# A four-layer graph network kernel: pooling product in two fp32r terms, bias rows loaded repeated, one semaphore per weight block, new instruction order

### What is the reference?

```python
x = layernorm(x + L0(x))   # L0: o = masked 8-head attention(x; w_qkv) @ w_proj + b_proj; o + layernorm(o)*gamma + beta
x = layernorm(x + L1(x))   # L1: masked 8-head attention with bq, bk, bv, then @ Wo + bo
x = layernorm(x + L2(x))   # L2: (norm_adj @ x) @ weight + bias
x = layernorm(x + L3(x))   # L3: A = adj @ x; C = adj @ x + b[node]
                           #     pre[o,i,n] = A[o,n] + (C - A)[o,i]; max over n of relu(pre)
```

### What was edited?

- `pool_product` takes two fp32r products, one with the rounded input (`pool_hi`, written by a new ScalarE cast) and one with the rest (`pool_lo`, written by a new GpSimd subtraction), in place of one fp32 product. `adj_T` becomes fp32r.
- Each of the five bias rows is loaded by a DMA that repeats it on all 128 partitions. `spread_rows` on TensorE and `save_rows` on ScalarE go; GpSimd adds two of the rows (`add_b_last`), and VectorE adds the folded bias to its row (`save_folded`, which was a ScalarE copy).
- The weight blocks k and v of layer A have a semaphore each; both used to wait for both.
- The steps -3 to 2 are written out for each engine; the repeated step starts at unit 3. Step, last units and first units have a new order on PE, ACT, DVE and POOL.
- The result of a unit is stored with a lag of 6 steps, not 5.

```diff
-STORE_LAG = 5
+STORE_LAG = 6
-        adj_T = sb("adj_T", [P, P])
+        adj_T = sb("adj_T", [P, P], F32R)
+        pool_hi = sb("pool_hi", [P, NB, D], F32R)
+        pool_lo = sb("pool_lo", [P, NB, D], F32R)
         def row(name):
-            return a[name].rearrange("(o d) -> o d", o=1)
+            return a[name].rearrange("(o d) -> o d", o=1).to_broadcast([P, D])
-            for n, (name, loads) in enumerate((("q_A", 1), ("kv_A", 2), ("kv_A", 2)))
+            for n, (name, loads) in enumerate((("q_A", 1), ("k_A", 1), ("v_A", 1)))
-        steps = range(-3, last_unit - 1)
+        steps = range(3, last_unit - 1)
-            def spread_rows():
-
-                pe.wait_ge(ones_ready, 1)
-                to, done = take_bank("rows_A", 0)
-                mm(to[:], ones[:], bias_row(0, 2), start=True, stop=True).then_inc(done, 1)
-                to, done = take_bank("rows_B", 0)
-                mm(to[:, 0:D], ones[:], bias_row(0), start=True, stop=False)
-                mm(to[:, 0:D], ones[:], bias_row(2), start=False, stop=True)
-                mm(to[:, D:], ones[:], bias_row(3), start=True, stop=True).then_inc(done, 1)
             def pool_product(u, part=0):
                 p = units[u][1]
-                pe.wait_ge(normed["C"], p + 1 + part)
+                pe.wait_ge(pool_hi_ready, p + 1 + part)
                 to, done = take_bank("pool", u, part)
                 cols = columns(u, part, D)
-                mm(to[:, cols], adj_T[:], flat(x_in("D", p))[:, cols], start=True, stop=True).then_inc(done, 1)
-
+                mm(to[:, cols], adj_T[:], flat(pool_hi)[:, cols], start=True, stop=False)
+                pe.wait_ge(pool_lo_ready, p + 1 + part)
+                mm(to[:, cols], adj_T[:], flat(pool_lo)[:, cols], start=False, stop=True).then_inc(done, 1)
+            transpose_input(0)
+            project(0, 0, "q")
+            project(0, 1, "k")
+            score_mask(0)
+            score(0, 0)
+            score(0, 2)
+            score(0, 1)
+            score(0, 3)
+            spread_columns()
+            transpose_input(1)
+            project_v(0)
...
             load_x(1)
-            for dst, src in const_loads:
+            for dst, src in column_loads:
                 sp.dma_start(dst, src).then_inc(const_loaded, 16)
+            for dst, name, of in row_loads[:3]:
+                sp.dma_start(dst[:], row(name)).then_inc(rows_loaded[of], 16)
             for src, dst, _, _, name, _ in weight_blocks[BLOCKS_A:]:
                 sp.dma_start(dst, src).then_inc(weights_loaded[name], 16)
+            for dst, name, of in row_loads[3:]:
+                sp.dma_start(dst[:], row(name)).then_inc(rows_loaded[of], 16)
...
+            def save_pool_hi(u, part=0):
+
+                p, cols = units[u][1], columns(u, part, D)
+                act.wait_ge(normed["C"], p + 1 + part)
+                if p:
+                    act.wait_ge(*filled("pool", unit_of["B", p - 1]))
+                    act.wait_ge(pool_lo_ready, p)
+                nc.scalar.copy(flat(pool_hi)[:, cols], flat(x_in("D", p))[:, cols]).then_inc(pool_hi_ready, 1)
+            def save_pool_lo(u, part=0):
+
+                p, cols = units[u][1], columns(u, part, D)
+                pool.wait_ge(pool_hi_ready, p + 1 + part)
+                tt(flat(pool_lo)[:, cols], flat(x_in("D", p))[:, cols], flat(pool_hi)[:, cols].bitcast(F32), ALU.subtract
+                   ).then_inc(pool_lo_ready, 1)
```

More of the change, by code:

```diff
@@ L167, in gnn_kernel @@
         const_loaded = sem("const_loaded")
-        weights_loaded = {name: sem(f"weights_loaded_{name}") for name in ("q_A", "kv_A", "out_A", "B", "conv")}
+        weights_loaded = {name: sem(f"weights_loaded_{name}") for name in ("q_A", "k_A", "v_A", "out_A", "B", "conv")}
         weights_hi = sem("weights_hi")
@@ L176, in gnn_kernel @@
         setup_pow = sem("setup_pow")
-        ones_ready = sem("ones_ready")
+        rows_loaded = {name: sem(f"rows_loaded_{name}") for name in ("A", "last", "attn", "conv")}
+        b_last_ready = sem("b_last_ready")
         x_loaded = [sem(f"x_loaded{n}") for n in range(2)]
@@ L261, in gnn_kernel @@
         out_dram = out.rearrange("(n b) t d -> n t b d", b=NB)
[L263 to L264 removed]
+        column_loads = [
             (column_rows[n:n + size], a[name].rearrange("(c p) -> c p", p=P))
@@ L267, in gnn_kernel @@
         ]
-        def bias_row(first, end=None):
-            return bias_rows[:, first * D:(end or first + 1) * D]
+        row_loads = [(b_proj, "L0_gnn_b_proj", "A"), (b_last, "L0_gnn_ln_beta", "last"), (gamma, "L0_gnn_ln_gamma", "A"),
+                     (b_attn, "L1_gnn_bo", "attn"), (b_conv, "L2_gnn_bias", "conv")]
         w_qkv = chunked("L0_gnn_w_qkv")
@@ new lines, in _ @@
+            probs_transpose(0, 1)
+            transpose_input(2)
+            score_mask(1)
+            probs_transpose(0, 0)
+            score(1, 0)
+            score(1, 1)
+            score(1, 2)
+            probs_transpose(0, 2)
+            score(1, 3)
+            probs_transpose(0, 3)
+            values(0)
+            project_v(1)
+            output(0)
+            project(2, 0, "q")
+            fold_bias()
+            project(2, 1, "k")
+            probs_transpose(1, 1)
+            score_mask(2)
@@ L494, in step @@
+            probs_transpose(1, 0)
+            score(2, 1)
+            probs_transpose(1, 2)
+            probs_transpose(1, 3)
+            score(2, 2)
+            score(2, 0)
+            score(2, 3)
+            values(1)
+            transpose_input(3)
+            project_v(2)
+            output(1)
             def step(u):
-                if is_unit(u, "B"): project(u, 0, "q")
+                if is_unit(u - 3, "B"): convolve(u - 3)
                 if is_unit(u - 2, "B"): output(u - 2)
-                if is_unit(u, "B"): project_v(u)
@@ L501, in step @@
+                if is_unit(u + 1, "A"): transpose_input(u + 1)
+                if is_unit(u, "A"): score(u, 0)
+                if is_unit(u, "A"): score(u, 2)
+                if is_unit(u - 1, "B"): probs_transpose(u - 1, 2)
+                if is_unit(u - 1, "A"): probs_transpose(u - 1, 1)
+                if is_unit(u, "A"): score(u, 1)
+                if is_unit(u, "B"): score_mask(u)
                 if is_unit(u - 1, "A"): probs_transpose(u - 1, 0)
-                if is_unit(u, "B"): score_mask(u)
+                if is_unit(u, "A"): score(u, 3)
@@ L555, in _ @@
             score(last_unit, 2)
+            probs_transpose(last_unit - 2, 3)
             score(last_unit, 1)
             score(last_unit, 3)
-            mix(last_unit - 2)
-            project_v(last_unit - 1)
-            project_v(last_unit)
-            pool_product(last_unit - 4)
[L562 to L570, removed]
+            values(last_unit - 2)
+            project_v(last_unit)
+            output(last_unit - 2)
+            probs_transpose(last_unit - 1, 0)
+            probs_transpose(last_unit - 1, 1)
+            probs_transpose(last_unit - 1, 2)
+            probs_transpose(last_unit - 1, 3)
+            values(last_unit - 1)
+            mix(last_unit - 2)
+            output(last_unit - 1)
+            convolve(last_unit - 2)
+            probs_transpose(last_unit, 1)
+            probs_transpose(last_unit, 3)
+            probs_transpose(last_unit, 0)
+            pool_product(last_unit - 4)
+            mix(last_unit - 1)
             values(last_unit)
-            probs_transpose(last_unit, 3)
             probs_transpose(last_unit, 2)
-            pool_product(last_unit - 2)
+            convolve(last_unit - 1)
             output(last_unit)
             values(last_unit, 1)
-            mix(last_unit - 1)
+            pool_product(last_unit - 2)
             output(last_unit, 1)
-            convolve(last_unit - 1)
+            mix(last_unit)
+            pool_product(last_unit - 1)
+            convolve(last_unit)
             mix(last_unit, 1)
-            mix(last_unit)
-            convolve(last_unit)
-            pool_product(last_unit - 1)
             convolve(last_unit, 1)
@@ L718, in save_pooled @@
                                ).then_inc(emptied_sem("pool", u, part), 1)
+            input_hi(0)
             split_weights(0, 1)
-            def step(u):
+            split_weights(1, 2)
+            split_weights(2, 3)
+            save_q(0)
+            save_k(0)
+            split_weights(3, 4)
+            save_columns()
+            exps(0, 0, 1)
+            input_hi(1)
+            exps(0, 0, 2)
+            exps(0, 0, 0)
+            exps(0, 0, 3)
+            save_v(0)
+            exps(0, 1, 1)
@@ new lines, in _ @@
+            exps(0, 1, 2)
+            exps(0, 1, 0)
+            exps(0, 1, 3)
+            save_q(1)
+            save_k(1)
+            input_hi(2)
+            save_probs(0, 1)
+            save_probs(0, 0)
+            save_probs(0, 2)
+            save_probs(0, 3)
+            exps(1, 0, 1)
+            heads_hi(0)
+            exps(1, 0, 2)
```

(146 more changed lines are left out.)

337 lines of the change are left out of this document (139 added, 198 removed).

### Where does the old version spend its time?

One profiled execution on the slowest core, in us unless ns is written; L12 is line 12 of the kernel. 1 busy time (PEld: TensorE's weight loads), 2 busy tenths in 40 slices (PEclk: granted clock), 3 DMA queues, 4 the chain that ended last, 5 costly groups with the idle time before them and its releaser, 6 DMA issues.

```text
span 251.7 us, 6603 instructions; the slowest of 8 cores (245.8 to 251.7 us)
## 1 busy us (share of the span) xinstructions
PE 226.9 (90%) x2379; PEld 190.6 (76%) x2379; DVE 199.1 (79%) x509; ACT 191.4 (76%) x722; POOL 139.3 (55%) x150
## 2 busy tenths in 40 slices
PE   7599999999899999999999999999999899787630
PEld 3488897788698989798979898888877688666410
DVE  0417168897977798889979996999788987898985
ACT  3328798899798979798979988897969697952330
POOL 1002807364729373917396558746695438974663
PEclk9998899999999999999999999999999999999975
DMA  6920110100010001000100100010001000011012
GB/s 144 240 86 4 42 44 1 44 0 4 0 44 3 0 4 47 0 3 0 44 0 4 46 0 3 0 44 0 5 3 42 3 0 3 3 42 44 0 42 83
DMA packets 7015, 7.04 MB, mean 28 GB/s; under 512 B 444, under 2 KB 6984, under 8 KB 6984
## 3 DMA queue, kind: packets, MB, share of 16 engines
q1 hardware_dynamic: 6984, 6.63, 8.9%
HBM read 4.53 MB, written 2.10 MB: 26 GB/s over the span
## 4 chain that ended last, share of the span: by engine, by line
PE 64%; DVE 12%; ACT 8%; POOL 6%; issue 4%; DMA 3%; SPq 1%; POOLq 0%; DVEq 0%
PE ring L354 15%; PE ring L400 9%; PE ring L425 9%; PE ring L367 7%; PE scores L390 6%; PE ring L413 5%; ACT probs L669 4%; PE scores L378 4%; POOL probs L1181 4%; DMA stage_A<-in_L_gnn_w_qkv 3%; PE ring L491 3%; PE ring L337 2%; PE ring L472 2%; ACT pT L676 1%; DVE neg_max L883 1%
## 5 line engine op out<-in xcount | busy, mean ns | idle before, releaser
L669 ACT ACTIVATE probs<-scores,neg_max 128x128 f32<-128x128 f32 x256 | 94.3, 442 | 8.7 <-DVE neg_max L883 8.7
L1181 POOL TENSOR_TENSOR probs<-probs,inv_denom 128x512 f32<-128x512 f32 x64 | 65.4, 1042 | 51.8 <-DVE inv_denom L889 51.8
L669 ACT ACTIVATION_READ_ACCUMULATOR probs<-scores,neg_max 128x1 f32 x256 | 71.6, 280 | 0.0
L883 DVE TENSOR_REDUCE neg_max<-scores 128x4 f32<-128x512 f32 x64 | 41.0, 681 | 9.3 <-PE scores L390 9.3
L676 ACT COPY pT<-ring 128x512 f32<-128x512 f32 x64 | 35.8, 620 | 9.1 <-PE ring L400 9.0
L400 PE MATMUL ring<-ident,probs 128*128 128x128 f32 x256 | 34.8, 276 | 2.7 <-POOL probs L1181 1.4
L400 PEld LDWEIGHTS ring<-ident,probs 128*128 128x128 f32 x256 | 27.9, 140 | 5.8 <-issue 2.3
L390 PEld LDWEIGHTS scores<-kT,qT 32*128 32x128 f32 x512 | 16.3, 185 | 10.8 <-issue 9.9
L390 PE MATMUL scores<-kT,qT 32*128 32x128 f32 x512 | 20.5, 287 | 0.8 <-ACT kT L654 0.7
L413 PE MATMUL ring<-pT,v 128*32 128x128 f32 x512 | 18.1, 276 | 0.5 <-ACT pT L676 0.4
L1194 POOL TENSOR_TENSOR rstd_C<-var_eps_C,minus_half 128x2 f32<-128x2 f32 (+1 forms) x9 | 6.1, 676 | 22.4 <-DVE var_eps_C L918 22.3
(11 more groups left out here) (145 smaller groups left out, 606.5 us busy)
## 6 DMA issues: line engine op xcount, KB each, us to landing
x_in_A<-in_x SPq DMA_DIRECT2D x8, 256.0 KB, 2.7
out<-result SPq DMA_DIRECT2D x7, 256.0 KB, 2.2
stage_A<-in_L_gnn_w_qkv SPq DMA_DIRECT2D x3, 256.0 KB, 4.7
stage_A<-in_L_gnn_w_proj SPq DMA_DIRECT2D x1, 256.0 KB, 8.3
stage_B<-in_L_gnn_Wq SPq DMA_DIRECT2D x1, 256.0 KB, 3.9
stage_B<-in_L_gnn_Wk SPq DMA_DIRECT2D x1, 256.0 KB, 4.2
stage_B<-in_L_gnn_Wv SPq DMA_DIRECT2D x1, 256.0 KB, 4.9
stage_B<-in_L_gnn_Wo SPq DMA_DIRECT2D x1, 256.0 KB, 5.8
```

Source lines behind the costliest of these rows:

```text
L669: last = nc.scalar.activation(probs[s][:, b, h, :], scores[g][:, slot * P:(slot + 1) * P], ACT.Exp, bias=neg_max[s][:, g, slot:slot + 1], ...
L883: nc.vector.tensor_reduce(neg_max[u % 2][:, g, :], scores[g][:].rearrange("p (n k) -> p n k", k=P), AX_X, ALU.max, negate=True).then_inc(m ...
L1181: tt(probs_, probs_, by, ALU.mult).then_inc(probs_ready[b * FC + c], 1)
```

### How long did it take before?

| | before |
|---|---|
| median of 3 runs | 252.47 us (252.46 to 252.55) |
| the profiled execution's own time | 253.67 us |
| its span on the slowest core (5) | 251.7 us |
| PE busy | 226.9 us (90%) |
| DVE busy | 199.1 us (79%) |
| ACT busy | 191.4 us (76%) |
| POOL busy | 139.3 us (55%) |
| share of PE in the chain that ended last | 64% |
| PE busy from 60 to 120 us and from 120 to 180 us | 58.90 and 60.00 us of 60 |
| PE busy from 230 to 240 us and from 240 us on | 5.63 us of 10, 1.92 us of 12 |
| DVE busy from 230 to 240 us | 9.52 us of 10 |
| granted PE clock from 20 to 30 us, from 30 to 240 us, from 240 us on | 0.83, 1.00, 0.59 |

### What happened to the run time?

New time over old: 1.0191, so slower.

The kernel became slower, not faster: 258.07 us median of 4 runs (256.87 to 258.95) against 252.51 us (252.46 to 254.4), ratio 1.0191 with a 95% interval of [1.0152, 1.0231]. The profiled execution took 257.76 us, and its cores spanned 250.9 to 256.0 us, against 245.8 to 251.7 us before. In some executions the cores of a die show a lower granted clock and take some per cent longer; all ratios and intervals leave these executions out.

A forecast was written before the change was run, and what follows sets the result against it. TensorE was taken to bound the kernel up to about 230 us, then VectorE and hops between engines. The terms gave 252.5 - 2.3 - 1.0 - 3.5 + 0.5 = 246.2 us; the likeliest case was put at 247.0, range 243.0 to 251.5.

The forecast's parts named there:

- three pieces of work leaving TensorE's queue: TensorE up to about 230 us: bias-row spreading 2.3 us, k's wait for weights 1.0 us, shorter pooling products 3.5 us.
- The row loads as harmless: At the start: five more loads of 128 KB, beside layer B's weights, which are wanted much later; no time added.
- Spreading of the bias rows and wait for k gone, 3.3 us: TensorE's queue at the head: spreading (19.85 to 22.19 us) gives 2.3 us; 1.0 of k's 1.84 us wait is given back.
- Pooling product, 0.55 us a pair, 3.5 us: TensorE's queue: two fp32r products take about 0.5 us, not 1.05, in six or seven pairs before 230 us.
- The end, 0.5 us more: Tail: cast and subtraction before each pooling product add about 0.2 us for each last product, 0.5 us together.
- The new order, unpriced, "can win only at both ends": All engines: no size given; TensorE has almost no idle time in the middle, and new waits can lose anywhere.
- The rival that the prediction named: Each pair: extra GpSimd and ScalarE work delays scaled probabilities, TensorE waits about 1 us more; 254 us; slower 0.11.

### Why was the prediction wrong?

The prediction was 247.0 us from 252.5 (243.0 to 251.5), by the sum of three pieces of work leaving TensorE's queue; the time became 258.07 us. The main cause is the loads of the bias rows, each of which reads one 1 KB row of HBM 128 times. The same kernel with its five loads of the same size and packets taken from 128 distinct rows each took 252.84 us, ratio 1.0001 [0.9969, 1.0033] to the kernel before, against 1.0191 [1.0152, 1.0231] with the repeated rows: so reading one row over and over costs 1.9%, about 4.8 us. Without any row loads it took 252.8 us, ratio 1.0021 [1.0000, 1.0041], so the bytes themselves cost nothing that was measured. That explains the loss against the kernel before, and not the whole miss: without the slow loads the kernel stands at the time of the kernel before and not at 247.0 us, because the 3.5 us forecast for the pooling product did not come and the new order costs time in the middle.

How it costs: on core 0 the DMA moved 113 GB/s from 10 to 13 us with repeated rows and 265 GB/s with distinct ones:

```profile
10.00:13.00 3.00, 3.00 (x28) 2.30 (x31) 1.04 (x3) 1.69 (x3) 0.00 (x0) 0.87 0.69 113
```

```profile
10.00:13.00 3.00, 3.00 (x15) 2.32 (x13) 1.04 (x3) 0.80 (x3) 1.09 (x3) 0.56 0.96 265
```

(Windows of core 0: stretch, length, busy time and instructions of PE, PEld, DVE, ACT and POOL, granted clock, DMA share, GB/s; the changed kernel first.) Everything behind the rows in the queue comes later, the third input too, and TensorE's new order has that input's transposes in front of the scores of the second pair. With repeated rows it landed at 21.4 to 25.4 us on the eight cores, with distinct ones at 17.4 to 20.2. So TensorE stands nearly still, and when it starts again its granted clock is low. Windows of core 0, changed kernel first, then with distinct rows:

```profile
20.00:25.00 5.00, 2.11 (x12) 1.34 (x13) 0.44 (x2) 3.09 (x12) 4.04 (x4) 0.94 0.32 74
25.00:30.00 5.00, 5.00 (x69) 3.78 (x67) 1.52 (x3) 1.89 (x5) 0.00 (x0) 0.72 0.19 52
```

```profile
20.00:25.00 5.00, 4.65 (x55) 3.21 (x54) 0.94 (x3) 4.72 (x18) 4.11 (x5) 1.00 0.01 2
25.00:30.00 5.00, 5.00 (x69) 4.48 (x66) 3.48 (x7) 4.57 (x21) 0.77 (x2) 1.00 0.23 56
```

2.11 us of matmuls against 4.65 in the first stretch, a granted clock of 0.72 against 1.00 in the second. On this core about 4 us is lost, all of it before the fourth pair enters: the mask product of its first layer (unit 4) starts at 63.3 us with repeated and at 59.5 us with distinct rows. From there to the same product of the last pair (unit 12) the two kernels run alike, 105.1 us each. Over the eight cores the mask product of the fourth pair starts at 60.6 to 65.3 us with repeated and at 59.0 to 60.8 with distinct rows, and the slowest core sets the time. The wait of GpSimd for the rows, the first thing that the trace shows, is real: on all eight cores the third input's load is issued 0.1 us after the GpSimd addition that waits for the rows. But it is only one of two ways in which the slow loads delay that input. With that wait taken away and the loads kept the kernel took 258.66 us, ratio 1.0219 [1.0125, 1.0313]: the issue then waited in the queue of loads, held to 14.2 to 17.0 us, and the input landed at 22.7 to 25.0 us.

The Trainium skill, "DMA: Bandwidth & Descriptors", says in "Rules for kernel authors" that a DMA's source may repeat, a broadcast. The runs agree that it may and put the price beside it, 62.0% against 47.5% of the engines' time for the same packets. The same page, under "Issuing engines are not separate DMA queues", says that DMAs started by different engines run on the same 16 DMA engines and interleave. Here SyncE starts every load, so no run shows the part on different engines; what the trace shows is that the other loads slow down too: on core 0 the four weight blocks of the second attention layer landed 8.1 to 11.5 us after their issue with repeated rows and 4.8 to 6.8 us with distinct ones, and the median of the four inputs was 4.9 against 2.9 us.

Point by point:

- **The row loads as harmless.** The prediction named five loads of 128 KB "beside the weights of layer B, which are wanted much later" and gave them no price. This is the step that failed: they slow whatever is queued behind them, and the third input was wanted at 21 us. It cost about 4.8 us.
- **Spreading of the bias rows and wait for k gone, 3.3 us.** Both did leave TensorE's queue. With no row loads, the stretches ahead of unit 4 and behind unit 12 together were 2.7 us shorter than before on core 0 (144.6 against 147.3 us). The sign was right; the size isn't measured by itself, because the new order and the two-term product act in these stretches too, and the new order does one convolution less and one pooling product more in them. The slow loads took it all back (148.4 us in the changed kernel).
- **Pooling product, 0.55 us a pair, 3.5 us.** In the queue the two terms took 0.63 us where one fp32 product took 1.05: 0.42 us. It shortened nothing. With the fp32 product put back in the changed kernel the time was 256.56 us, ratio 1.0170 [1.0131, 1.0209], not to be told from the 1.0191 with two terms; in the traces four pairs of the middle took 104.3 to 104.4 us with one product and 105.1 to 105.2 with two, over the eight cores. In the repeated step two pairs took 53.4 to 53.5 us with two terms and 53.1 to 53.2 with one product, where 1.1 us less was forecast. The failed step is the assumption that a shorter queue is a shorter time. In the new order TensorE waits for a result of VectorE in front of one of these three products, 0.42 us with two terms and 0.45 with one, so the cast and the subtraction don't make this wait. What sets the pace of the pairs in the new order, and which of the cast and the subtraction costs the 0.3 us, isn't shown.
- **The end, 0.5 us more.** From the normalised input to the copy of the last product 2.24 us against 1.65, so 0.6 us for the last one alone, where 0.2 was forecast for each; in the traces of core 0 the part behind unit 12 was 0.7 us longer with two terms than with one, where 0.5 was forecast for all of them together. The sum was about right, the single term three times too small.
- **The new order, unpriced, "can win only at both ends".** It loses in the middle: from one pooling product to the one two pairs later, which is equal work, TensorE took 52.0 to 52.1 us before and 53.1 to 53.2 in the new order with the fp32 product of before, about 0.6 us a pair on all eight cores (the store lag of 6 steps is in the second number too). But the new mechanisms in the old order took 267.71 us, ratio 1.0614 [1.0591, 1.0638], and the new order with only the last units in the old one 261.19 us, ratio 1.0337 [1.0287, 1.0387]. So the new order is a price in the middle and yet the better of the two for the new work, as it was placed in the old one. The rival that the prediction named, extra GpSimd and ScalarE work that delays the scaled probabilities, is what happened in the old order (9.0 us of TensorE's waits there were for them). In the changed kernel it is not the cause: TensorE waited 1.9 us for them on core 0, and the loss went with the row loads.

What stays open: why reading one row 128 times is slow, as only the throughput was seen, and whether it is the repetition by itself or also the place of these five small tensors, as the distinct rows were taken from other tensors; what the new mechanisms would cost in the old order in a better placement; and what makes up the 0.6 us a pair of the new order.

### What carries over to other kernels?

Price a load by the stretch in which it is queued, not by when its own data is wanted: ask which later load stands behind it and who waits for that one. To get a row onto all partitions, reading it from HBM once for each partition was the dear way here; compare it with a product against ones (2.3 us of TensorE) before taking it, and test it by reading distinct rows of the same size. Work that leaves the busiest engine's queue is worth something only where that queue sets the pace: here two pairs took 53.4 us with the shorter product and 53.2 with the longer one. When a wait is taken away and nothing is won, look for a second wait on the same way before calling the first one harmless. And compare two orders only over a stretch in which both do the same work.

### What did the runs show of the hardware?

- Five loads of 128 packets of 1 KB from one row each, among 4414 packets, took the share of the 16 engines' time in the first 30 us from 47.5% to 62.0% on core 0 (45.8 to 49.7% against 53.7 to 66.1% over the eight cores), and the throughput from 10 to 13 us from 265 to 113 GB/s (265 to 329 against 91 to 125); with distinct rows the same loads made no difference to the time (1.0001).
- A single issue on the queue of loads, 0.47 us for the first ones, took up to 2.35 us on core 0 while the DMA was behind. So the queue held back a load that was free to go: its last condition was met at 11.8 us, and it was issued at 16.66.
- After the stretch with 2.11 us of matmuls in 5 us, the granted clock was 0.72 over the next 5 us (a mean over the two levels, 1.2 and 2.4 GHz), where without the gap, with 4.65 us of matmuls, it was 1.00.
